# Moving the expert halves of the first three rows: from eight steps of their own to four shared steps

### What does this kernel compute?

```python
def attn(x):                       # x: [4, 512, 128] f32, 16 heads of 8, latent width 32
    Q = (x @ W_dq) @ W_uq; K = (x @ W_dkv) @ W_uk; V = (x @ W_dkv) @ W_uv
    s = where(causal, Q K^T / sqrt(8), -inf)
    return (softmax(s) @ V) @ W_o

def ffn(x):                        # 8 experts of 128 -> 128, the best two of each token
    gates = softmax(x @ Wg + bg); g, idx = top_k(gates, 2); g = g / sum(g)
    expert_out = einsum('nd,edo->neo', x, We) + be
    return sum(take(expert_out, idx) * g)

x = x + attn(layernorm(x))
x = x + ffn(layernorm(x))
```

### Which lines change?

Eight constants give the step of each expert half, counted from the row's base step 24·(2r+3). In the kernel before each half has a step of its own, two to six steps apart; after the change both halves of a tile stand in one step, five steps after the tile before.

```diff
-MOE = (30, 32, 34, 38, 40, 44, 48, 50)
+MOE = (30, 30, 35, 35, 40, 40, 45, 45)
```

### What did one profiled run look like?

One profiled execution on the slowest core, in us unless ns is written; L12 is line 12 of the kernel. 1 busy time (PEld: TensorE's weight loads), 2 busy tenths in 40 slices (PEclk: granted clock), 3 DMA queues, 4 the chain that ended last, 5 costly groups with the idle time before them and its releaser, 6 DMA issues.

```text
span 228.6 us, 6912 instructions
## 1 busy us (share of the span) xinstructions
PE 198.9 (87%) x2736; PEld 98.7 (43%) x2736; DVE 163.5 (72%) x473; ACT 124.4 (54%) x277; POOL 79.3 (35%) x122
## 2 busy tenths in 40 slices
PE   7989997898889678989998899899979799997980
PEld 2453443353344335643543465344435354454430
DVE  5547969877976688897749788876678942136876
ACT  3392005465745546646668547476675567773370
POOL 7389990102212200102654110055550101616654
PEclk9999998599979999999999999999999999999997
DMA  5255542462223422100000000000000000000001
GB/s 143 56 152 127 139 131 96 129 157 58 83 97 92 118 93 96 49 3 3 16 11 17 11 3 7 3 0 19 24 13 3 3 3 4 11 16 11 0 11 46
DMA packets 16847, 11.74 MB, mean 51 GB/s; under 512 B 4432, under 2 KB 16432, under 8 KB 16816
## 3 DMA queue, kind: packets, MB, share of 16 engines
q1 hardware_dynamic: 15072, 9.58, 15.0%
q0 software_dynamic: 768, 1.57, 2.5%
q10 hardware_dynamic: 976, 0.16, 0.4%
HBM read 1.73 MB, written 1.05 MB: 12 GB/s over the span
## 4 chain that ended last, share of the span: by engine, by line
PE 49%; DVE 26%; POOL 8%; ACT 7%; issue 6%; DMA 1%; SPq 1%; ACTq 0%; DVEq 0%; POOLq 0%
PE PV L719 9%; DVE MX L1105 8%; DVE TOK L1085 5%; PE SM L652 5%; PE SA L697 4%; PE MB L794 3%; PE MB L596 3%; PE MA L794 3%; POOL RS L498 3%; PE SA L691 3%; PE SM L646 3%; DVE ST L1067 2%; PE MA L617 2%; ACT FT L951 2%; PE MB L736 2%
## 5 line engine op out<-in xcount | busy, mean ns | idle before, releaser
L1105 DVE TENSOR_REDUCE MX<-SM 128x1 f32<-128x512 f32 (+5 forms) x192 | 98.6, 552 | 25.8 <-PE SM L652 25.0
L930 ACT ACTIVATE PR<-SA 128x512 f32<-128x512 f32 x136 | 78.2, 599 | 55.8 <-PE SA L697 50.4
L652 PE MATMUL SM<-KS,QS 64*64 64x64 bf16 (+7 forms) x512 | 57.9, 292 | 0.0
L697 PE MATMUL SA<-QS,KS 64*64 64x64 bf16 (+5 forms) x504 | 47.6, 287 | 0.0
L646 PE MATMUL SM<-MSK,identb 64*64 64x64 bf16 (+1 forms) x384 | 41.7, 217 | 6.5 <-DVE MX L1105 6.2
L719 PE MATMUL PV<-PR,VB 128*32 128x256 f32 (+7 forms) x544 | 40.9, 413 | 0.0
L523 POOL TENSOR_TENSOR PROD<-PROD 128x512 f32<-128x512 f32 x12 | 15.3, 1273 | 56.0 <-ACT PROD L967 56.0
L691 PE MATMUL SA<-MSK,identb 64*64 64x128 bf16 (+2 forms) x272 | 30.3, 230 | 2.9 <-ACT PR L930 1.6
L691 PEld LDWEIGHTS SA<-MSK,identb 64*64 64x64 bf16 x272 | 13.7, 106 | 38.4 <-ACT PR L930 24.0
L498 POOL TENSOR_TENSOR RS<-VE,mhalf 128x4 f32<-128x4 f32 (+1 forms) x9 | 8.6, 950 | 54.3 <-DVE VE L1075 54.2
L646 PEld LDWEIGHTS SM<-MSK,identb 64*64 64x64 bf16 x384 | 19.4, 106 | 16.6 <-DVE MX L1105 11.7
(11 more groups left out here) (165 smaller groups left out, 254.0 us busy)
## 6 DMA issues: line engine op xcount, KB each, us to landing
QS<-PT SPq DMA_DIRECT2D x48, 64.0 KB, 2.1
KS<-PT POOLq DMA_DIRECT2D x24, 64.0 KB, 2.3
KS<-PT SPq DMA_DIRECT2D x24, 64.0 KB, 2.1
X<-in_L_attn_x_dram SPq DMA_DIRECT2D x4, 256.0 KB, 3.6
QS<-ZR SPq DMA_DIRECT2D x8, 128.0 KB, 3.1
KS<-ON SPq DMA_DIRECT2D x8, 128.0 KB, 2.9
out_dram<-TOK SPq DMA_DIRECT2D x15, 64.0 KB, 1.5
WE<-in_L_ffn_We_dram SPq DMA_DIRECT2D x1, 512.0 KB, 5.4
```

The source lines that it names most:

```text
L652: last = pe.matmul(bank[SUB * s:SUB * s + SUB, SUB * c * j:SUB * c * (j + 1)], QS[k, b, h, SUB * i:SUB * c], KS[k, b, h, 0:SUB * c], start ...
L697: last = pe.matmul(bank[SUB * s:SUB * s + SUB, at:at + SUB * n], KS[k, b, h, SUB * i:SUB * i + SUB], QS[k, b, h, SUB * q:SUB * (q + n)], s ...
L930: act.activation(PR[:, turn_of % NPR, q:q + m, 0:w], att_bank(u, t)[:, :].rearrange("p (j w) -> p j w", j=m), ACT.Exp, scale=SCALE).then_i ...
L1105: dve.tensor_reduce(MX[:, u % 2, q:q + m, c - 1], SM[F % NSM][:, 0:m * SUB * c].rearrange("p (j w) -> p j w", j=m), AX.X, ALU.max).then_in ...
```

### What were the times without the change?

| what | before |
|---|---|
| time, median of 3 runs (lowest to highest) | 231.58 us (231.33 to 231.74) |
| time of the profiled execution | 230.39 us |
| its span in the trace | 228.6 us |
| TensorE busy over the span | 198.9 us (87%) |
| VectorE busy over the span | 163.5 us (72%) |
| ScalarE busy over the span | 124.4 us (54%) |
| GpSimd busy over the span | 79.3 us (35%) |
| TensorE, 96 to 121 us (experts of the first row) | 23.54 us of 25.00 |
| TensorE, 121 to 145 us (no experts) | 20.70 us of 24.00 |
| TensorE, 145 to 171 us (experts of the second row) | 24.24 us of 26.00 |
| TensorE, 195 to 211 us (the last steps) | 14.45 us of 16.00 |

### What was expected?

The prediction took TensorE as the limit while a row's experts are due, busy 23.54 of 25.00 us. Its sum was 231.58 - 1.2 + 0.3 + 0.1 = 230.8 us, with a range from 229.6 to 232.2 us.

### Faster or slower?

The kernel now needs 5.8% more time.

The changed kernel took 244.83 us (median of 4 runs, 244.0 to 245.13) beside 231.46 us of the kernel before (4 runs, 230.72 to 231.74): a ratio of 1.058, 95% interval 1.0535 to 1.0626. The span of the profiled execution grew from 228.6 to 243.2 us.

A forecast was written before the change was run, and what follows sets the result against it.

The forecast's parts named there:

- the prediction's term for the expert halves that covered TensorE's waits at the unit ends: At unit ends, steps 120 and 168, the expert halves that covered TensorE's waits are gone: 0.1 us added.
- In the stream I therefore expect next to nothing: While a row's experts are due: TensorE's work is unchanged, VectorE and ScalarE have slack, so next to no change.
- The gain at the end: Last row's norm on VectorE: the third row's third-tile sums end before it, so the path shortens by 1.2 us.
- The moved half: Its 1.02 us of matmuls, now before the last row's first transposes, may delay that row's y by some 0.3 us.
- The way to the other side: Steps 120 and 168: new TensorE waits, 0.6 us shift rows, up to 1.0 maxima; norm unimproved; half of 3.2 gives 233.2 us.

### Why was the prediction wrong?

Forecast were 230.8 us, a small gain; measured were 244.83 us, 13.4 us more than before.

**The main cause: at two unit ends TensorE ran out of work while SyncE's queue held the shift rows back. The prediction put 0.1 us on it.** The change puts a row's last expert half at step 45, so the store of its tile lands on the step that ends a unit, ahead of the shift rows that TensorE needs to start the next unit. The store waits for GpSimd's sums, and SyncE issued the shift rows 2.1 us after they were made. In the kernel before the store of another tile held them back nearly as long, 1.9 us, but TensorE had two expert halves, 2.5 us of work, to do meanwhile. The change moved these away, and TensorE waited 2.1 us in each of two units. With only the store and the shift rows exchanged in the queue, the changed kernel took 238.22 us, 6.6 us less, and no wait for the shift rows was longer than 0.6 us. With all pairs undone but the last half left at step 45, so that the store stayed in front, it still took 241.04 us, and 233.88 us once the shift rows went first. The step that failed is the prediction's term for the expert halves that covered TensorE's waits at the unit ends, 0.1 us. It followed the new table through TensorE, VectorE, ScalarE and GpSimd, and never asked where the fifth user of the table, the store, stands in its own queue. That the lost cover is the other half of this cause is read from the traces; no run put the two halves back.

**The clock behind the wait was left out too.** With each of the two waits TensorE's granted clock fell from 1.00 to 0.50, for about 10 and 7 us. With useless matmuls put into the wait, the shift rows as late as before, the clock stayed at 1.00 and the kernel took 239.39 us, 5.4 us less. In the profiled executions the exchange of the two issues is worth 8.8 us from step 96 to the end, and the filled wait 5.4 us. So the larger part of what the held store cost is the clock and not the wait.

**"In the stream I therefore expect next to nothing" failed for the pairs as well.** It rested on VectorE and ScalarE having slack while TensorE is the limit. On average they have it. But while TensorE works on a pair ScalarE has no high half to weigh: it waited 22.2 us in all for TensorE ahead of the weighing, 3.1 us before and 5.3 us with the halves apart again. Then the weighing and the exponentials come due together, and with two banks of scores TensorE must wait; this reason is read from the rows, and the number of banks was not varied. TensorE's waits for the exponentials went from 1.6 to 6.3 us, 1.9 us of them in each of the first two rows' expert steps, where there were none before and none with the halves apart. With the halves in steps of their own and the shift rows first, the kernel took 233.88 us, where the pairs with the shift rows first took 238.22: the pairs cost 4.3 us, 3.8 us in the profiled executions.

**The lost cover costs something in an open queue too.** With no pairs and no held store the kernel was still 2.3 us slower in the profiled executions, 2.9 us by the medians. Behind a unit end that has lost its expert halves, TensorE's matmuls wait 0.4 us for the shift rows and 0.4 us for ScalarE there, and neither wait was there before. No run isolates this part.

**The gain at the end came, and was spent.** The sums of the third row's third tile were to be over before the last row's norm, so that its two instructions need not wait for GpSimd. They took 0.60 us instead of 2.09, and from their start to the second half's residual sum on VectorE it took 222.52 to 226.15, or 3.6 us, instead of 206.79 to 211.50, or 4.7 us: 1.1 us gained where 1.2 were forecast. The moved half, now ahead of that row's first transposes, was priced at 0.3 us. The time from TensorE's last turn of a unit's maxima, at step 192, to these instructions grew by 1.1 us, from 23.8 to 24.9. From that turn to the end both kernels take 45.6 us. Without the pairs that first part is 24.8 us as well, so it is the earlier place of the halves and not their pairing that costs here.

The way to the other side that the prediction named, new waits at steps 120 and 168 from the loss of cover, was the right place with the wrong sizes. It had 0.6 us for the shift rows at each, where 2.1 us were measured, up to 1.0 us for the maxima, for which the waits stayed (6.2 us in all before, 6.1 us after), and nothing for the clock.

### What carries over to other kernels?

When a table of steps moves work, ask what that work covered: shift rows that left their queue 1.9 us late cost TensorE's matmuls nothing as long as there was work beside them, and 2.1 us of idle time when it was gone. Follow each user of the table to its queue, the stores too: SyncE worked through its list in order, and a store that waited for late results held back transfers that were ready. Where one step has several issues, put first what another engine waits for. And price a new wait of TensorE with the time at the lower clock that may follow, which here was more than the wait.

### What did the runs show of the hardware that was not expected?

TensorE waited 2.1 us in two units, and its granted clock fell to 0.50 (1.2 of 2.4 GHz). In the first it fell within the wait (0.82 in the mean of 126 to 127 us) and stayed low from 127 to 136 us, while from 128 to 136 us the engine was busy for 7.15 of 8.00 us. In the second TensorE had worked at 1.00 for 1.8 us after the wait, and the clock fell between 181 and 182 us, in a further wait of 0.99 us for ScalarE; in the kernel before a wait of 0.99 us at the same place (125.72 us) left it at 1.00. With the 2.1 us filled in both units the clock stayed at 1.00, for 5.4 us less in all. The Trainium skill, in "TensorE: Matmul & The Clock Gate", Part 1, says that the throttled state is the default and that activity releases it. The two traces agree: 0.72 without and 1.00 with the added matmuls, in the mean of 122 to 140 us.

Two normalising instructions of VectorE took 2.09 us while GpSimd summed, each ending about 0.1 us after one of GpSimd's instructions did, and 0.60 us when GpSimd was idle. The Trainium skill, in "SBUF — State Buffer", section "SBUF: two separate sides", calls the port pair that VectorE and GpSimd share an exclusive lock: whichever starts first, a GpSimd instruction or a VectorE instruction in a two-port mode or with two inputs in SBUF, holds it for its whole length. These times agree with that, GpSimd's sum having started first (206.72 and 206.79 us); in which mode VectorE ran is not in the trace.
